# Transformer tower on one core: score rows of two heads in the two halves of the partitions, row maxima taken over two PSUM banks at a time

## Chip, core and metric

The kernel runs on one core of a Trainium2 chip. The metric is the device time of one execution in microseconds; less is better. PE is the matrix engine, DVE the vector engine, ACT the scalar engine, POOL GpSimd, SP the engine that issues the DMAs. PSUM has eight banks of 512 fp32 numbers in each of the 128 partitions.

## The reference, cut to what matters

Four sequences of 512 tokens go through a token mixer, an attention block with 16 heads of width 16, and a feed-forward block. The part that the change touches is the softmax over the scores:

```python
h = _L0_tok_ref(x, ...)                      # one-hot, Toeplitz mix, causal product
qkv = einsum('bne,fe->bnf', _layernorm(h), qkv_w) + qkv_b
scores = einsum('bnhd,bmhd->bhnm', q, k) / sqrt(16)
attn = softmax(scores, axis=-1)
out = einsum('bhnm,bmhd->bnhd', attn, v)     # then out_w, residual, feed-forward
```

All is fp32. The kernel gets fp32 accuracy from faster fp32r products by splitting each operand in a high and a low part and summing three products.

## The kernel before

The sequences are worked one after the other in a loop of PE, DVE, ACT, POOL and SP programs that are written out by hand and meet only at semaphores. While the attention of sequence b runs, the token part of sequence b+1 is done in its gaps, so that each turn of the loop starts with the queries and keys of its own sequence ready. Sequences are counted from 0 here; the last one, 3, has no next one to do work for.

The heads are in four groups of four. For a head, `k_stack` and `q_stack` hold the split parts of keys and queries stacked on the partitions (three slots of 16 rows: high, low, high against high, high, low), so one matmul gives the full product. The split parts are brought there by DMA: three transfers for the keys and three for the queries of a group (`k_rows`, `q_rows`). The scores are computed twice:

- `scores_for_max(n)`, line 895, makes one 128x512 block of the scores of one head, and DVE reduces it to row maxima (`max_of`, line 615). There are 64 such blocks for a sequence, 16 (`MG`) for a group. When a group is reduced, `turn_max` transposes the maxima, ACT and DVE split them, and `stack_max` has SP write them as two more rows into `q_stack`, at partitions 96 and 97 (two DMAs).
- `scoresT_block(s, i)`, line 943, makes the transposed block with the maximum subtracted (98 rows), and ACT takes the exponential into `probs` (line 449). Four of them, i = 0 to 3, are a step s; there are 16 steps. `weigh_values(s-1)`, line 956, multiplies step s-1's exponentials with the values: four products in four column quarters of PE.

`LEAD` score blocks are done before the first step, the others one by one between the transposed blocks. Since a queue is worked in order, a wait of PE for a bank holds all that stands behind it. The blocks for the maxima turn through three banks (4 to 6, later 3 to 5). The transposed ones turn through banks 0 to 2: block n waits until exponential n-3 is done. From block 44 (`WIDE`) on they turn through five banks. The next sequence's token products (`qg_product` line 812, `ev_product` line 829, `mix_product` line 820) stand between the score blocks ahead of step 0, and its `att_product` in steps 10 to 13. `turn_out` (line 967) transposes a finished group.

SP issues, for each sequence: stacks of groups 0 and 1 (12 transfers, the moment their parts are ready), four stores of the previous sequence's output, the next token indices, stacks of group 2, the maxima of groups 0 and 1, a wait for 16 transposed blocks, stacks of group 3 (its place in the stacks is that of group 0, since `SLOTS` is 3), the maxima of groups 2 and 3.

## Time and profile before

| what | us |
|---|---|
| device time, median of 3 runs | 543.95 |
| lowest and highest of the runs | 540.07, 544.83 |
| span of the profiled execution, first to last instruction | 542.1 |
| median less that span (what lies around it) | 1.85 |
| PE, DVE, ACT busy in the span | 471.8, 350.1, 278.0 |

The trace shows instructions inside the span. The two numbers are from different executions; the 1.85 us between them are taken as what start and end cost. The last attention phase lies at 427 to 495 us, the one of sequence 1 at 182 to 252 us.

### The profile page before, as it was taken

The page shows a single profiled execution, that of the slowest core. Times are in us where ns is not written, and L with a number is a line of the kernel's source. Part 1 is how long each engine was busy: PE and PEld are TensorE (multiplying, and loading weights), DVE is VectorE, ACT ScalarE, POOL GpSimd, SP SyncE. Part 2 cuts the span into 40 slices and gives each one's busy share as a digit, 9 for nine tenths or more (in the row PEclk, how much of TensorE's full clock was granted, in tenths as well). Part 3 has the DMA queues.
Part 4 walks back from the last instruction along what each step waited for, and adds up shares of the span by engine and source line. Part 5 has one row for each costly group of instructions (what it writes and reads, how often), then busy time and mean ns, then how long its engine had stood idle before and what let it go on. Part 6 is the DMA issues. An engine that isn't in the chain of part 4 may idle for free.

```text
span 542.1 us, 7894 instructions
## 1 busy us (share of the span) xinstructions
PE 471.8 (87%) x2520; PEld 324.1 (60%) x2520; DVE 350.1 (65%) x697; ACT 278.0 (51%) x505; POOL 77.2 (14%) x80
## 2 busy tenths in 40 slices
PE   4837899999799799999799799999799799997696
PEld 2735664455589564555689564555689555543586
DVE  3364696752787598752787688752687696732672
ACT  2311345676475246667465247666465115686372
POOL 3830000000240010000241020000242020000250
PEclk9877688999899999999899999999899957999799
DMA  7005903104001932104001942204000940304001
GB/s 224 0 1 75 119 2 48 15 1 157 1 1 32 161 41 42 18 1 155 0 0 24 156 53 36 24 1 155 0 0 18 144 54 23 39 1 156 1 1 39
DMA packets 15411, 27.40 MB, mean 51 GB/s; under 512 B 3232, under 2 KB 7200, under 8 KB 14368
## 3 DMA queue, kind: packets, MB, share of 16 engines
q1 hardware_dynamic: 15392, 27.16, 26.3%
q8 instruction: 10, 0.16, 0.1%
q14 instruction: 9, 0.07, 0.1%
HBM read 12.21 MB, written 2.10 MB: 26 GB/s over the span
## 4 chain that ended last, share of the span: by engine, by line
PE 62%; DVE 15%; DMA 9%; SPq 4%; issue 4%; ACT 4%; DVEq 1%; POOL 0%; ACTq 0%; POOLq 0%
PE bank L943 12%; PE bank L796 12%; PE bank L895 10%; PE bank L956 9%; DMA q_stack<-qk_l 8%; PE bank L1107 7%; DVE row_max L615 3%; PE bank L867 3%; SPq L248 2%; DVE probs L729 2%; PE bank L812 2%; DVE probs L720 2%; PE bank L1033 2%; SPq L253 2%; PE bank L829 2%
## 5 line engine op out<-in xcount | busy, mean ns | idle before, releaser
L615 DVE TENSOR_REDUCE row_max<-bank 128x1 f32<-128x512 f32 x256 | 160.6, 681 | 37.0 <-PE bank L895 36.9
L449 ACT ACTIVATE probs<-bank 128x512 f32<-128x512 f32 x256 | 139.1, 600 | 69.9 <-PE bank L943 69.3
L895 PE MATMUL bank<-k_stack,q_stack 80*128 80x512 f32 x256 | 113.0, 466 | 19.3 <-DMA q_stack<-qk_l 11.5
L943 PE MATMUL bank<-q_stack,k_stack 98*128 98x512 f32 x256 | 104.9, 442 | 0.6 <-DVE xT_l L556 0.5
L943 PEld LDWEIGHTS bank<-q_stack,k_stack 98*128 98x128 f32 x256 | 48.0, 197 | 61.0 <-ACT probs L449 39.0
L895 PEld LDWEIGHTS bank<-k_stack,q_stack 80*128 80x128 f32 x256 | 53.0, 210 | 48.1 <-DVE row_max L615 25.0
L956 PE MATMUL bank<-probs,v_ext 128*32 128x512 f32 x512 | 69.9, 619 | 2.7 <-ACT probs L449 2.7
L345 POOL TENSOR_TENSOR rstd<-var_eps,minus_half 128x4 f32<-128x4 f32 (+2 forms) x12 | 13.0, 1087 | 329.8 <-DVE var_eps L582 329.8
L1107 PE MATMUL bank<-pool_a,hidT_h 128*128 128x256 f32 x256 | 47.6, 286 | 2.9 <-DVE hidT_l L773 2.8
L796 PE MATMUL bank<-xT_h,pool_a 128*128 128x512 f32 x128 | 43.3, 394 | 2.8 <-POOL pool_a L363 2.8
L1107 PEld LDWEIGHTS bank<-pool_a,hidT_h 128*128 128x128 f32 x256 | 40.4, 191 | 6.4 <-issue 4.3
L593 DVE TENSOR_TENSOR xT_l<-bank,xT_h 128x512 fp32r<-128x512 f32 x24 | 16.3, 691 | 38.6 <-ACT xT_h L407 38.6
L1107 PE MATMUL bank<-pool_a,hidT_l 128*128 128x256 f32 x128 | 36.2, 283 | 0.0
L412 ACT ACTIVATE qk_h<-bank,qk_bias 128x512 fp32r<-128x512 f32 x16 | 11.0, 688 | 45.4 <-PE bank L796 45.4
L773 DVE TENSOR_TENSOR hidT_l<-probs,hidT_h 128x512 fp32r<-128x512 f32 x32 | 26.6, 841 | 11.6 <-ACT hidT_h L492 11.6
L498 ACT ACTIVATE probs<-bank,b_col 128x512 f32<-128x512 f32 x32 | 21.9, 684 | 17.8 <-PE bank L796 16.3
L796 PEld LDWEIGHTS bank<-xT_h,pool_a 128*128 128x128 f32 x128 | 24.1, 189 | 8.0 <-issue 3.5
L363 POOL TENSOR_TENSOR pool_a<-probs,pool_a 128x512 fp32r<-128x512 f32 x16 | 23.9, 1494 | 34.8 <-ACT pool_a L479 34.8
L492 ACT ACTIVATE hidT_h<-probs 128x512 fp32r<-128x512 f32 x32 | 20.1, 629 | 14.9 <-PE bank L1107 14.9
L599 DVE SCALAR_TENSOR_TENSOR qk_l<-bank,qk_bias,qk_h 128x512 fp32r<-128x512 f32 x16 | 12.0, 751 | 22.2 <-ACT qk_h L412 22.2
L796 PE MATMUL bank<-xT_l,pool_a 128*128 128x512 f32 x64 | 25.2, 393 | 0.0
L1107 PEld LDWEIGHTS bank<-pool_a,hidT_l 128*128 128x128 f32 x128 | 24.4, 191 | 0.0
(128 smaller groups left out, 718.2 us busy)
## 6 DMA issues: line engine op xcount, KB each, us to landing
k_stack<-qk_h SPq DMA_DIRECT2D x32, 128.0 KB, 4.3
q_stack<-qk_h SPq DMA_DIRECT2D x32, 128.0 KB, 5.3
probs<-in_w1T_dram SPq DMA_DIRECT2D x4, 1024.0 KB, 4.8
probs<-in_w2T_dram SPq DMA_DIRECT2D x4, 1024.0 KB, 4.8
k_stack<-qk_l SPq DMA_DIRECT2D x16, 128.0 KB, 3.9
q_stack<-qk_l SPq DMA_DIRECT2D x16, 128.0 KB, 5.7
out_dram<-h SPq DMA_DIRECT2D x16, 128.0 KB, 6.8
idx_row<-in_idx_dram SPq DMA_DIRECT2D x5, 256.0 KB, 7.3
```

Source lines behind the costliest of these rows:

```text
L363: pool.tensor_tensor(w1_now[1][:, :, cols], w1_full[:, :, cols], f32(w1_now[0][:, :, cols]), ALU.subtract).then_inc(S["w1_l"], 1)
L449: act.activation(probs_ring[:, s % PROBS, i, :], bank[scoresT_bank(n)], ACT.Exp, scale=float(HD) ** -0.5).then_inc(S["exped"], 1)
L492: act.activation(hidT[0][:, k % RING, :], gelu[:, k % GELUS, :], ACT.Copy).then_inc(S["hid_h"], 1)
L498: act.activation(gelu[:, k % GELUS, :], bank[UP[k % 4]], ACT.Gelu, bias=b1_col[:, k:k + 1])\
L593: dve.tensor_tensor(xT[1][:, j, :], bank[TURN[n][j]], f32(xT[0][:, j, :]), ALU.subtract).then_inc(S["xT_l"], 1)
L615: dve.reduce_max(row_max[:, g % 2, at:at + 1], bank[max_bank(n)], axis=AX.X)\
L773: dve.tensor_tensor(hidT[1][:, k % RING, :], gelu[:, k % GELUS, :], f32(hidT[0][:, k % RING, :]), ALU.subtract).then_inc(S["hid_l"], 1)
L796: last = pe.matmul(out, lhs(a, k), rhs(c, k), start=(n == 0), stop=(n == len(passes) - 1))
L895: pe.matmul(bank[max_bank(n)], q_stack[0:80, g % SLOTS, at + P * i:at + P * (i + 1)], k_stack[0:80, g % SLOTS, at:at + T], start=True, sto ...
L943: pe.matmul(bank[scoresT_bank(n)], k_stack[0:STK, g % SLOTS, T * i + P * kb:T * i + P * (kb + 1)], q_stack[0:STK, g % SLOTS, T * i:T * (i ...
L956: last = pe.matmul(bank[6][VW * i:VW * (i + 1), :], v_ext[:, kb, GH * g + i, :], probs_ring[:, s % PROBS, i, :], start=(kb == 0), stop=(kb ...
L1107: last = pe.matmul(bank[SUM[i]][:, 0:D], hidT[a][:, k % RING, P * i:P * (i + 1)], w2_now[c][:, k, :], start=(k == 0 and n == 0), stop=(k = ...
```

## The change

The stacks of a group are laid out anew. Heads 0 and 2 of a group have their rows in partitions 0 to 49, heads 1 and 3 in partitions 64 to 113, two heads wide instead of four (`HALF`, `par`). Each place holds 48 rows of parts, and two rows of maxima right behind them. All four groups have a place of their own, so the wait for 16 transposed blocks is gone. Each stack transfer becomes two of half the size; the two transfers of maxima become four.

`scores_for_max(m)` makes the blocks of two heads with two matmuls of 48 rows, one from each half of the partitions, into two adjacent banks, and one reduction of 1024 columns takes both maxima. There are 32 such pairs. They turn through two pairs of banks (2, 3 and 4, 5; one of the first uses 6, 7). The transposed scores have 50 rows, alternate between the halves, and turn through banks 0 and 1 until block 44: block n waits for exponential n-2. The next sequence's `qg` and `ev` products also use banks 0 and 1 only. In a step the order on PE is now two transposed blocks, a pair, two transposed blocks, a pair, the weighing.

```diff
+HALF = 64
+QKROWS = 3 * HD
+STK = QKROWS + 2
+MP = MG // 2
+LEAD = MP + 4
+EARLY = 2
...
+        k_stack = sb("k_stack", [P, NG, 2 * T], F32R)
+        q_stack = sb("q_stack", [P, NG, 2 * T], F32R)
...
-        QG, EV, MIX = (0, 1, 2, 3), (0, 1, 2, 3), (0, 1)
+        QG, EV, MIX = (0, 1, 0, 1), (0, 1, 0, 1), (0, 1)
...
-        def max_bank(n):
+        def max_bank(m):
-            return (4 if n < LEAD else 3) + n % 3
+            return 6 if m == 1 else 2 if m % 2 else 4
         def scoresT_bank(n):
-            return n % 3 if n < WIDE else (2, 0, 1, 3, 5)[(n - WIDE) % 5]
+            return n % 2 if n < WIDE else (2, 3, 5, 0, 1)[(n - WIDE) % 5]
...
             def k_rows(g):
                 for slot, part in enumerate((0, 1, 0)):
-                    sp.dma_start(f32(k_stack[HD * slot:HD * (slot + 1), g % SLOTS, :]),
-                                 f32(qk[part][GR * (g % 2):GR * (g % 2 + 1), 2 + g // 2, :])).then_inc(stack_in[g], 16)
+                    for par in range(2):
+                        row, src = HALF * par + HD * slot, slice(GR * (g % 2) + par, GR * (g % 2 + 1), 2)
+                        sp.dma_start(f32(k_stack[row:row + HD, g, :]),
+                                     f32(qk[part][src, 2 + g // 2, :])).then_inc(stack_in[g], 16)
...
                 stack_max(0)
-                stack_max(1)
-                wait("scoresT", MG)
                 k_rows(3)
                 q_rows(3)
+                stack_max(1)
                 stack_max(2)
...
-                dve.reduce_max(row_max[:, g % 2, at:at + 1], bank[max_bank(n)], axis=AX.X)\
+                dve.reduce_max(row_max[:, g % 2, at::MP], psum[:, first:first + 2 * T].rearrange("p (a n) -> p a n", a=2),
+                               axis=AX.X).then_inc(S["reduced"], 1)
...
+                at = T * j
+                for par in range(2):
+                    rows = slice(HALF * par, HALF * par + QKROWS)
+                    last = pe.matmul(bank[max_bank(m) + par], q_stack[rows, g, at + P * i:at + P * (i + 1)],
+                                     k_stack[rows, g, at:at + T], start=True, stop=True)
+                last.then_inc(S["scores"], 1)
...
-                    if n >= 3:
-                        wait("exped", n - 2 if n < WIDE + 3 else n - 4)
+                    if 2 <= n < WIDE:
+                        wait("exped", n - 1)
+                    elif n >= WIDE + 3:
+                        wait("exped", n - 4)
...
                     for i in range(GH):
                         scoresT_block(s, i)
-                        more_scores(1)
+                        if i % 2:
+                            more_scores(1)
```

What this does to PE's queue in a step of the attention loop. Before, each transposed block (line 943) is followed by a block for the maxima (line 895); here are blocks 5 to 7 and the first weighing:

```order
L943 MATMUL bank2<-q_stack,k_stack 128x512 [waits exped]
L191 REGISTER_ALU
L895 MATMUL bank5<-k_stack,q_stack 128x512 [waits reduced]
L943 MATMUL bank0<-q_stack,k_stack 128x512 [waits exped]
L191 REGISTER_ALU
L895 MATMUL bank3<-k_stack,q_stack 128x512 [waits reduced]
L943 MATMUL bank1<-q_stack,k_stack 128x512 [waits exped]
L191 REGISTER_ALU
L895 MATMUL bank4<-k_stack,q_stack 128x512 [waits reduced]
L956 MATMUL bank6<-probs,v_ext 32x512 [waits exped,reduced]
```

After, at the same place (line 958 is the transposed block, 907 the pair, 969 the weighing):

```order
L958 MATMUL psum<-q_stack,k_stack 128x512 [waits exped]
L191 REGISTER_ALU
L958 MATMUL psum<-q_stack,k_stack 128x512 [waits exped]
L191 REGISTER_ALU
L907 MATMUL psum<-k_stack,q_stack 128x512 [waits reduced]
L907 MATMUL psum<-k_stack,q_stack 128x512
L969 MATMUL psum<-probs,v_ext 32x512 [waits exped]
```

Both blocks ahead of the last pair of a step are now behind their own wait for an exponential, and the pair and the weighing are behind them.

SP's queue from the stacks of group 2 on, before:

```order
L248 DMA k_stack<-qk_h 16x4x512 [waits qk_l,qk_h]
L248 DMA k_stack<-qk_l 16x4x512
L248 DMA k_stack<-qk_h 16x4x512
L253 DMA q_stack<-qk_h 16x4x512 x2
L253 DMA q_stack<-qk_l 16x4x512
L191 REGISTER_ALU
L278 DMA q_stack<-neg_max_h 1x16x128 [waits max_l,max_h]
L278 DMA q_stack<-neg_max_l 1x16x128
```

and after:

```order
L250 DMA k_stack<-qk_h 16x2x512 [waits qk_l,qk_h]
L250 DMA k_stack<-qk_h 16x2x512
L250 DMA k_stack<-qk_l 16x2x512 x2
L250 DMA k_stack<-qk_h 16x2x512 x2
L257 DMA q_stack<-qk_h 16x2x512 x4
L257 DMA q_stack<-qk_l 16x2x512 x2
L191 REGISTER_ALU
L284 DMA q_stack<-neg_max_h 1x8x128 [waits max_l,max_h]
L284 DMA q_stack<-neg_max_h 1x8x128
L284 DMA q_stack<-neg_max_l 1x8x128 x2
```

The maxima of group 0, which step 0 needs, stand behind 12 issues of group 2's stacks where 6 stood, and are 4 issues where they were 2.

## Rows read from the trace of the kernel before

**Rows 1.** The page, section 4: shares of the chain, by engine.

```profile
PE 62%; DVE 15%; DMA 9%; SPq 4%; issue 4%; ACT 4%; DVEq 1%; POOL 0%; ACTq 0%; POOLq 0%
```

**Rows 2.** The page, section 5: four costliest groups; columns: work, busy us, mean ns, idle before.

```profile
L615 DVE TENSOR_REDUCE row_max<-bank 128x1 f32<-128x512 f32 x256 | 160.6, 681 | 37.0 <-PE bank L895 36.9
L449 ACT ACTIVATE probs<-bank 128x512 f32<-128x512 f32 x256 | 139.1, 600 | 69.9 <-PE bank L943 69.3
L895 PE MATMUL bank<-k_stack,q_stack 80*128 80x512 f32 x256 | 113.0, 466 | 19.3 <-DMA q_stack<-qk_l 11.5
L943 PE MATMUL bank<-q_stack,k_stack 98*128 98x512 f32 x256 | 104.9, 442 | 0.6 <-DVE xT_l L556 0.5
```

**Rows 3.** Timeline of PE, sequence 1, one step: start us, us, engine, line, work, count.

```profile
212.14 1.06 PE L956 MATMUL bank<-probs,v_ext 128*32 128x512 f32 x8
213.14 0.50 PE L943 MATMUL bank<-q_stack,k_stack 98*128 98x512 f32 x1
213.48 0.40 PE L895 MATMUL bank<-k_stack,q_stack 80*128 80x512 f32 x1
...
214.89 0.39 PE L895 MATMUL bank<-k_stack,q_stack 80*128 80x512 f32 x1
215.21 1.06 PE L956 MATMUL bank<-probs,v_ext 128*32 128x512 f32 x8
...
218.18 0.60 PE L967 MATMUL bank<-one_r,attT 128*128 128x128 f32 x4
```

**Rows 4.** Timelines of ACT and DVE, the same steps; idle time and its end in brackets.

```profile
213.76 2.06 ACT L449 ACTIVATE probs<-bank 128x512 f32<-128x512 f32 x4 [1.01 <-PE bank L943]
...
217.32 0.59 ACT L455 ACTIVATE attT<-bank 128x512 f32<-128x512 f32 x1
...
213.92 2.48 DVE L615 TENSOR_REDUCE row_max<-bank 128x1 f32<-128x512 f32 x4 [0.59 <-PE bank L895]
```

**Rows 5.** Timelines of ACT and PE where PE waited for an exponential, sequence 1.

```profile
249.75 2.32 ACT L449 ACTIVATE probs<-bank 128x512 f32<-128x512 f32 x4 [0.26 <-PE bank L943]
...
252.12 1.06 PE L956 MATMUL bank<-probs,v_ext 128*32 128x512 f32 x8 [0.69 <-ACT probs L449]
```

**Rows 6.** Timelines of PE and ACT, sequence 3, first weighing, low clock.

```profile
450.21 0.63 PE L895 MATMUL bank<-k_stack,q_stack 80*128 80x512 f32 x1
450.77 1.94 PE L956 MATMUL bank<-probs,v_ext 128*32 128x512 f32 x8
452.64 0.80 PE L943 MATMUL bank<-q_stack,k_stack 98*128 98x512 f32 x1
...
453.47 1.14 ACT L449 ACTIVATE probs<-bank 128x512 f32<-128x512 f32 x2 [2.42 <-PE bank L943]
```

**Rows 7.** Windows, PE: stretch, us, busy (instructions), granted clock, DMA share, GB/s.

```profile
447.00:450.00 3.00, 3.00 (x9) 0.50 0.00 0
454.00:457.00 3.00, 3.00 (x17) 1.00 0.00 0
```

**Rows 8.** Timeline of SP's DMA issues and, last, PE's first transposed scores of sequence 3.

```profile
172.41 0.60 SPq L248 DMA_DIRECT2D k_stack<-qk_h  x1
...
179.93 0.60 SPq L253 DMA_DIRECT2D q_stack<-qk_l  x1
...
417.82 0.61 SPq L248 DMA_DIRECT2D k_stack<-qk_h  x1
...
441.74 0.59 SPq L278 DMA_DIRECT2D q_stack<-neg_max_l  x1
...
443.65 0.79 PE L943 MATMUL bank<-q_stack,k_stack 98*128 98x512 f32 x1
```

**Rows 9.** Timeline of PE, sequence 1: first transposed scores, first and tenth weighing.

```profile
200.76 0.50 PE L943 MATMUL bank<-q_stack,k_stack 98*128 98x512 f32 x1 [0.17 <-DVE xT_l L556]
...
205.88 1.06 PE L956 MATMUL bank<-probs,v_ext 128*32 128x512 f32 x8
...
236.07 1.07 PE L956 MATMUL bank<-probs,v_ext 128*32 128x512 f32 x8
```

More of the change, by code:

```diff
@@ L138, in tower_kernel @@
         wstage = probs[:, :]
-        def pb(name, shape):
-            return ctx.enter_context(nc.psum_tensor(name, shape, F32))
-        bank = [pb(f"bank{n}", [P, T])[:, :] for n in range(8)]
-        QG, EV, MIX = (0, 1, 2, 3), (0, 1, 2, 3), (0, 1)
+        psum = ctx.enter_context(nc.psum_tensor("psum", [P, 8 * T], F32))
+        bank = [psum[:, T * n:T * (n + 1)] for n in range(8)]
+        QG, EV, MIX = (0, 1, 0, 1), (0, 1, 0, 1), (0, 1)
         ATT_FIRST, TOK_FIRST = (2, 3, 0, 1), (2, 3, 0, 1)
@@ L277, in stack_max @@
                     for part in range(2):
-                        sp.dma_start(f32(q_stack[MAXROW + part:MAXROW + part + 1, g % SLOTS, :]),
-                                     f32(neg_max[part][:, g % 2, :])).then_inc(max_in[g], 16)
+                        for par in range(2):
+                            row = HALF * par + QKROWS + part
+                            sp.dma_start(f32(q_stack[row:row + 1, g, :]),
+                                         f32(neg_max[part][MG // 2 * par:MG // 2 * (par + 1), g % 2, :]))\
+                                .then_inc(max_in[g], 16)
                 if more:
@@ L621, in values_and_maxima @@
                     values(wait, i)
-                for n in range(EARLY):
-                    if n in QK_AT:
-                        qk_low(wait, 2 + QK_AT.index(n))
-                    max_of(wait, n)
+                for m in range(EARLY):
+                    qk_low(wait, 2 + m)
+                    max_of(wait, m)
             first = seq_waits(dve, 0)
@@ L668, in normalise @@
                         .then_inc(S["att_out"], 1)
-                for n in range(EARLY, MG + 5):
-                    max_of(wait, n)
-                    if n == MG + 1:
+                for m in range(EARLY, LEAD - 1):
+                    max_of(wait, m)
+                    if m == MP:
                         max_low(0)
-                    if more and n >= MG + 3:
-                        mix_low(wait_next, n - MG - 3)
-                for n in range(MG + 5, NG * MG):
-                    max_of(wait, n)
-                    if n % MG == 2 and n > 2 * MG:
-                        max_low(n // MG - 1)
-                    if n == 3 * MG - 1:
+                    if more and m > MP:
+                        mix_low(wait_next, m - MP - 1)
+                for m in range(LEAD - 1, NG * MP):
+                    max_of(wait, m)
+                    if m % MP == 1 and m > 2 * MP:
+                        max_low(m // MP - 1)
+                    if m == 3 * MP - 1:
                         normalise(0)
@@ L807, in _, with qg_product @@
                 last.then_inc(g_made, 1)
-            def qg_product(j, part):
+            def qg_product(wait, j, part):
+                if j:
+                    wait("qg_made", part + 1)
                 for k in range(ND):
@@ L825, in ev_product @@
             def ev_product(wait, i):
-                wait("qg_made", i + 1)
+                if i < 2:
+                    wait("qg_made", i + 3)
+                else:
+                    wait("ev_made", i - 1)
                 for part in range(2):
@@ L850, in _ @@
                 for part in range(2):
-                    qg_product(j, part)
+                    qg_product(first, j, part)
             for i in range(NT):
@@ L937, in scoresT_block @@
                     if kb == 0 and i == 0:
-                        pe.wait_ge(max_in[g], b * 32 + 32)
-                    if n >= 3:
-                        wait("exped", n - 2 if n < WIDE + 3 else n - 4)
+                        pe.wait_ge(max_in[g], b * 64 + 64)
+                    if 2 <= n < WIDE:
+                        wait("exped", n - 1)
+                    elif n >= WIDE + 3:
+                        wait("exped", n - 4)
                     if n == WIDE:
-                        wait("reduced", NG * MG)
-                    pe.matmul(bank[scoresT_bank(n)], k_stack[0:STK, g % SLOTS, T * i + P * kb:T * i + P * (kb + 1)],
-                              q_stack[0:STK, g % SLOTS, T * i:T * (i + 1)], start=True, stop=True)\
+                        wait("reduced", NG * MP)
+                    at, rows = T * (i // 2), slice(HALF * (i % 2), HALF * (i % 2) + STK)
+                    pe.matmul(bank[scoresT_bank(n)], k_stack[rows, g, at + P * kb:at + P * (kb + 1)],
+                              q_stack[rows, g, at:at + T], start=True, stop=True)\
                         .then_inc(S["scoresT"], 1)
@@ L968, in turn_out @@
                     last.then_inc(S["att_turned"], 1)
-                left = iter(range(EARLY, NG * MG))
+                left = iter(range(EARLY, NG * MP))
                 def more_scores(count):
-                    for n in islice(left, count):
-                        scores_for_max(b, 0, n)
+                    for m in islice(left, count):
+                        scores_for_max(b, 0, m)
                 if more:
```

85 lines of the change are left out of this document (36 added, 49 removed).

## Prediction

> **What bounds the kernel now.** I read the chain of waits first: PE has 62% of it [rows 1]. Then the costliest groups [rows 2]. The reductions and the exponentials idle because PE has not delivered (36.9 and 69.3 us), while the transposed blocks hardly idle at all (0.6 us). So in the attention phases PE's queue sets the pace and the other two follow. The timeline of one step shows how [rows 3]: weighing at 212.14, eight matmuls of 512 columns from 213.14 on, the next weighing at 215.21, a step of 3.07 us. From it I take: 1.00 from a weighing to the next matmul, 0.34 from that to the one behind it, (214.89 - 213.48) / 6 = 0.235 between later ones, 0.32 from the last to the weighing. ACT does its four exponentials in 2.06 and idles 1.01; DVE does four reductions in 2.48 and idles 0.59 [rows 4]. One exponential is 0.60 long [rows 2], so four follow at (2.06 - 0.60) / 3 = 0.49; reductions follow at (2.48 - 0.68) / 3 = 0.60. A block that starts at 213.14 has its exponential start at 213.76: 0.62. Where PE waited for ACT it started 0.05 after the exponential's end (249.75 + 2.32 = 252.07, start 252.12) [rows 5].
>
> The sum below is made against the profiled execution, span 542.1; the runs' median is 1.85 above it, which the change doesn't touch, so differences are added to 543.95.
>
> **Two banks for the transposed blocks: the main term.** Before, a block waits for the exponential three blocks back, which is always done. After, it waits for the one two back, and a pair and the weighing stand behind it in PE's queue. I follow one step from a weighing's start. First block at 1.00. Its exponential starts 0.62 later and ends after 0.60; the second one ends 0.49 after it. The fourth block needs the second exponential's bank: start 0.05 after that. The pair behind it: its second matmul 0.34 later, if the two halves run at once. The weighing 0.32 behind. Sum 1.00 + 0.62 + 0.60 + 0.49 + 0.05 + 0.34 + 0.32 = 3.42 for a step that takes 3.07 now. All terms are latencies, none gets shorter with half the rows. PE's own work in it shrinks to 4 x 0.235 + 1.00, and DVE's to two reductions. A reduction of 1024 columns isn't in the trace: between 0.60 and 2 x 0.60; I take 1.15, since of 681 ns most must be columns. 2.3 a step, no bound here.
>
> From the first weighing to the tenth, sequence 1 takes 236.07 - 205.88 = 30.19 [rows 9]; the others 30.2 to 31.6, the longest in sequence 0, where one weighing is at low clock. After: 9 x 3.42 = 30.8. In two of these steps ACT copies a finished group between first and second exponential, which now lies on the path (0.48, from 217.32 on [rows 4]), and PE transposes it (218.18 to the weighing at 218.72, 0.54 [rows 3]): +2.0. Then the maxima. Those of group 1 are turned after the first pair of step 2, but split by DVE only behind the second pair's reduction, some 5.0 after the first weighing; four issues instead of two take 1.8 to the last one's start, and landing 1.9 (441.74 to 443.65 [rows 8]): 8.7, while step 4 wants them at 2 x 3.42 + 1.00 = 7.8. So 0.9 of waiting, for groups 1 and 2 alike. Sum 34.6, 4.4 more than now, in sequence 0 3.0 more: **+16.2** at full clock. The removed wait for 16 transposed blocks is in the 30.19 already: a share of the 11.5 us in which line 895 waited for `q_stack` [rows 2], so it is not counted again. Steps from block 44 on keep their five banks: no difference.
>
> **The opening** (first block to first weighing) is 5.12 in sequences 1 and 2 [rows 9], 7.12 in sequence 3, where the clock is low (443.65 to 450.77 [rows 6, 8]), and between these in sequence 0. After, blocks 2k and 2k+1 wait for a trip of 0.05 + 0.62 + 0.60 = 1.27: 0.62 + 0.49 + 0.60 + 2 x 1.27 + 0.05 + 0.34 + 0.32 = 4.96. Four reductions of 1.15 fit beside. That is -3.8 in all at full clock; at low clock some 6.0 each, **0**.
>
> **SP's queue ahead of step 0.** 12 issues take 172.41 to 179.93, about 0.65 each [rows 8], near 0.6 of it whatever is moved, since the 8 KB maxima take 0.59 too. I price half-size transfers the same; the lower end is half. After, the last issue of the maxima is the 45th (24 stacks, 4 stores, indices, 12 stacks, 4): 172.41 + 44 x 0.65 = 201.0, landed at 202.9, against the first block at 200.76: +2.1 in sequences 1 and 2. In sequence 3 (no indices) 417.82 + 43 x 0.65 + 1.9 = 447.7 against 443.65: +4.0. In sequence 0 nothing is stored, DVE stays last, and 12 reductions for 24 give about -1. Sum **+7.2**. Lower end: halves at half the price would leave DVE last everywhere, about -4.
>
> **Clock.** At low clock the weighing is 1.87, exponentials start 0.83 after a block, and a weighing comes 0.56 behind the last matmul [rows 6]: 1.87 + 0.83 + 0.60 + 0.49 + 0.05 + 2 x 0.235 + 0.56 = 4.87 a step instead of 3.42. Would it be low? Between 447 and 450 PE ran matmuls of 98 and 80 rows without a gap, at a granted clock of 0.50; by 454, after the first weighing, it was 1.00 [rows 7]. So even unbroken matmuls of few rows left it at the lower of its two levels (1.2 of 2.4 GHz), and the weighing, which fills all rows, came before the rise. After the change these matmuls have 48 and 50 rows and PE waits for a third of the step, so I expect the phase to begin low and to rise during the first weighings. I take the opening and two weighings of each sequence: 2 x 1.45 x 4 = 11.6; with the slower steps group 1's maxima are in time (-3.6). **+8.0**, and the opening's -3.8 is lost. Ends: 0 weighings and all nine.
>
> Sum: 16.2 + 0 + 7.2 + 8.0 = +31.4, **575 us**. With the clock high throughout 16.2 - 3.8 + 7.2 = +19.6, 564; with four low weighings 587. The first stacks (PE waits for them already) come some 0.5 later, inside SP's term. Pool's start-up fills are one instead of two, hidden: stacks are not wanted before 45 us. The `qg` and `ev` products on two banks wait for ACT's copies of 0.6, beside a reduction of 1.15: hidden while DVE or SP is last there.
>
> **Pages beside it.** The weighing shows tiles at work: eight records of 512 columns in 1.06 us [rows 3]. The Trainium skill (TensorE: Matmul & The Clock Gate, Part 3: Packing small matmuls) says that matmuls in different row groups run at the same time, so a pair would cost one; no row tiles are in this trace. By that rule the 3.42 stands; by the other bound a pair costs 0.235 more. Against the change speaks a rule of Perfetto Trace Analysis (Optimizing Tensor Performance, Matmuls) of the Trainium skill: independent groups should rotate through PSUM banks so that evacuation overlaps the next matmuls. ACT's idle 1.01 a step shows that three banks were enough; by the rule two would be the cause of the loss above.
>
> **Rivals.**
> - The clock stays low until the full-row `att_product`s of step 10. For it: the back-to-back stretch at 0.50. Against: it rose at a weighing. Nine steps at 4.87 plus 2 x 1.5 are 46.8, +16.6 a sequence (15.2 in sequence 0), 65 in all, with SP 616 us.
> - The halves don't overlap: one matmul of 0.235 more in some 11 steps of four sequences, +10, 586.
> - Faster: the round trip doesn't hold PE, the busy sums decide. Then a step is DVE's 2 x 1.15 and 0.25 of small work, 2.55; nine steps with turn-outs 24.0, -6.2 a sequence (-7.6 in sequence 0), -26; with -3.8 and +7.2 that is 521. For it: ACT and DVE together idle 1.6 a step and PE loses 0.94 of work. Against: every term of the trip is read from rows. It decides from a step under 2.9 on.
> - Nearly the same: steps of 3.42 at full clock, but half-size issues so cheap that SP and the maxima are never late: 16.2 - 7.2 - 3.8 = +5, 549.
>
> **Chances.** Forecast (564 to 587) 0.5; low clock to step 10 0.17; no overlap 0.1; faster 0.13; nearly the same 0.1. A measurement of this kernel tells about 1% from no change. The range leaves out the faster case and the end of the low-clock one: 541 to 613. Faster by over 1% 0.13, within 1% 0.10, slower 0.77.
>
> **What would show it.** Weighings 3.4 apart, with ACT idle before the first exponential and PE idle until the second one's end; a wait of PE for the maxima's DMA ahead of steps 0, 4 and 8; granted clock 0.5 at the start of each attention phase; the matmuls of a pair starting together. Wrong if weighings are under 3.1 apart, if SP issues half-size transfers in 0.3, or if the clock is high from step 0.

## Result and profile after

| | before | after |
|---|---|---|
| median of 4 runs | 542.29 us (540.07 to 544.83) | 619.77 us (618.52 to 622.97) |
| profiled execution's span | 542.1 us | 617.9 us |
| mean granted clock | 0.928 | 0.798 |
| PE's share of the chain | 62% [rows 1] | 58%, with SP's queue at 15% instead of 4% |

The ratio is 1.1447, interval 1.1385 to 1.1509: the change costs 77 us. The forecast was 575, the range ended at 613; the low-clock rival said 616.

The page's chain, by engine, answers to [rows 1]:

```profile
PE 58%; SPq 15%; DVE 11%; ACT 7%; issue 5%; DMA 3%; DVEq 0%; POOL 0%; ACTq 0%; POOLq 0%
```

The costliest groups of the page after answer to [rows 2]: columns are work, busy us, mean ns, idle time before and who ended it.

```profile
L619 DVE TENSOR_REDUCE row_max<-psum 128x2 f32<-128x1024 f32 x128 | 154.3, 1222 | 106.8 <-PE psum L907 106.7
L454 ACT ACTIVATE probs<-psum 128x512 f32<-128x512 f32 x256 | 139.6, 598 | 144.4 <-PE psum L958 143.8
L958 PE MATMUL psum<-q_stack,k_stack 50*128 50x512 f32 x256 | 111.5, 662 | 30.0 <-DMA q_stack<-neg_max_l 18.6
L907 PE MATMUL psum<-k_stack,q_stack 48*128 48x512 f32 x256 | 96.3, 610 | 16.8 <-DMA q_stack<-qk_l 11.8
```

The same 256 matmuls of 512 columns now take 662 ns on the average instead of 442, although they use half the rows. DVE's and ACT's own work is nearly as before (154.3 and 139.6 us). ACT's idle time has doubled (69.9 to 144.4) and DVE's has almost tripled (37.0 to 106.8): both wait for PE. What PE does in a step shows its timeline; the first block is sequence 0, the second sequence 1.

```profile
110.14 1.07 PE L969 MATMUL psum<-probs,v_ext 128*32 128x512 f32 x8
111.14 0.50 PE L958 MATMUL psum<-q_stack,k_stack 50*128 50x512 f32 x2
111.48 0.40 PE L907 MATMUL psum<-k_stack,q_stack 48*128 48x512 f32 x2
112.40 0.99 PE L958 MATMUL psum<-q_stack,k_stack 50*128 50x512 f32 x2 [0.52 <-ACT probs L454]
112.97 0.65 PE L907 MATMUL psum<-k_stack,q_stack 48*128 48x512 f32 x2
113.56 1.07 PE L969 MATMUL psum<-probs,v_ext 128*32 128x512 f32 x8
...
236.42 1.93 PE L969 MATMUL psum<-probs,v_ext 128*32 128x512 f32 x8
238.29 0.79 PE L958 MATMUL psum<-q_stack,k_stack 50*128 50x512 f32 x2
238.88 0.63 PE L907 MATMUL psum<-k_stack,q_stack 48*128 48x512 f32 x2
239.84 1.28 PE L958 MATMUL psum<-q_stack,k_stack 50*128 50x512 f32 x2 [0.34 <-ACT probs L454]
240.43 1.12 PE L907 MATMUL psum<-k_stack,q_stack 48*128 48x512 f32 x2
241.48 1.08 PE L969 MATMUL psum<-probs,v_ext 128*32 128x512 f32 x4
```

At full clock the step is 113.56 - 110.14 = 3.42 us, the forecast to the hundredth, with PE idle until the exponential has freed a bank (0.52). The pair at 111.48 takes 0.40 for two matmuls, no more than one of [rows 3]: the halves do run together. In sequence 1 the same step takes 241.48 - 236.42 = 5.06. Most steps are of that kind: of the 36 between first and tenth weighings only two, one in sequence 0 and one in sequence 3, ran whole at full clock. Two windows over sequence 1's steps, before and after; the columns are stretch, us, PE busy, the other engines' busy times, granted clock, DMA share and GB/s:

```profile
206.00:236.00 30.00, 29.38 (x157) 15.65 (x155) 23.19 (x43) 19.34 (x41) 0.00 (x0) 1.00 0.20 27
```

```profile
226.38:272.00 45.62, 43.22 (x149) 13.95 (x148) 22.39 (x23) 18.93 (x37) 0.00 (x0) 0.50 0.02 5
```

PE is busy for 95% of that time after the change and is granted 1.2 of its 2.4 GHz throughout. The window leaves out the end of the ninth step, in which the clock rose to 1.00. From the timelines, the four sequences cut at the same marks (first k transfer, first transposed block, first weighing, tenth weighing):

| stretch, sum of four sequences | before | after | difference | forecast |
|---|---|---|---|---|
| first k transfer to first transposed block | 112.4 | 119.5 | +7.2 | +7.2 |
| from there to the first weighing | 23.6 | 24.0 | +0.4 | 0 |
| first to tenth weighing | 122.3 | 187.3 | +65.0 | +16.2 + 8.0 |
| tenth to sixteenth weighing | 62.3 | 62.0 | -0.2 | 0 |
| start of the kernel to first k transfer | 45.6 | 49.4 | +3.8 | 0 |

So one stretch holds the miss. SP's issues in sequence 1, against [rows 8]:

```profile
189.37 1.26 SPq L250 DMA_DIRECT2D k_stack<-qk_h  x2
...
197.87 1.23 SPq L250 DMA_DIRECT2D k_stack<-qk_h  x2
...
216.64 1.43 SPq L284 DMA_DIRECT2D q_stack<-neg_max_h  x2
218.11 1.31 SPq L284 DMA_DIRECT2D q_stack<-neg_max_l  x2
...
220.61 0.50 PE L958 MATMUL psum<-q_stack,k_stack 50*128 50x512 f32 x2 [4.29 <-DMA q_stack<-neg_max_l]
```

A transfer of half the size costs SP the same, 1.23 for two, and PE waits 4.29 us for the last transfer of the maxima.

### The profile page after: what moved, and what is told of

Same layout as the page of the kernel before. It is cut to its first block, busy times and chain, and to the rows that moved or that the text cites. A ratio compares the mean times of both kernels' runs of the same rounds, so it can differ in the third digit from the quotient of the medians.

```text
span 617.9 us, 7854 instructions
## 1 busy us (share of the span) xinstructions
PE 518.0 (84%) x2520; PEld 301.1 (49%) x2520; DVE 345.9 (56%) x569; ACT 278.8 (45%) x505; POOL 70.7 (11%) x79
## 4 chain that ended last, share of the span: by engine, by line
PE 58%; SPq 15%; DVE 11%; ACT 7%; issue 5%; DMA 3%; DVEq 0%; POOL 0%; ACTq 0%; POOLq 0%
PE psum L958 15%; PE psum L969 13%; PE psum L799 10%; PE psum L1119 6%; SPq L257 6%; SPq L250 6%; ACT probs L454 4%; PE psum L907 4%; PE psum L875 3%; SPq L284 2%; DMA q_stack<-neg_max_l 2%; PE psum L980 2%; DVE probs L732 2%; DVE probs L723 2%; PE psum L1045 1%
## 5 line engine op out<-in xcount | busy, mean ns | idle before, releaser
L619 DVE TENSOR_REDUCE row_max<-psum 128x2 f32<-128x1024 f32 x128 | 154.3, 1222 | 106.8 <-PE psum L907 106.7
L454 ACT ACTIVATE probs<-psum 128x512 f32<-128x512 f32 x256 | 139.6, 598 | 144.4 <-PE psum L958 143.8
L958 PE MATMUL psum<-q_stack,k_stack 50*128 50x512 f32 x256 | 111.5, 662 | 30.0 <-DMA q_stack<-neg_max_l 18.6
L958 PEld LDWEIGHTS psum<-q_stack,k_stack 50*128 50x128 f32 x256 | 44.3, 242 | 149.1 <-ACT probs L454 64.9
L907 PE MATMUL psum<-k_stack,q_stack 48*128 48x512 f32 x256 | 96.3, 610 | 16.8 <-DMA q_stack<-qk_l 11.8
L969 PE MATMUL psum<-probs,v_ext 128*32 128x512 f32 x512 | 95.9, 832 | 2.9 <-ACT probs L454 2.9
L907 PEld LDWEIGHTS psum<-k_stack,q_stack 48*128 48x128 f32 x256 | 40.4, 269 | 31.3 <-DMA q_stack<-qk_l 13.5
L1119 PE MATMUL psum<-pool_a,hidT_h 128*128 128x256 f32 x256 | 47.6, 285 | 2.9 <-DVE hidT_l L776 2.8
L799 PE MATMUL psum<-xT_h,pool_a 128*128 128x512 f32 x128 | 43.2, 393 | 2.8 <-POOL pool_a L368 2.7
L1119 PEld LDWEIGHTS psum<-pool_a,hidT_h 128*128 128x128 f32 x256 | 40.4, 191 | 6.4 <-issue 4.3
L503 ACT ACTIVATE probs<-psum,b_col 128x512 f32<-128x512 f32 x32 | 21.9, 684 | 17.7 <-PE psum L799 16.2
```

What stands on the lines that cost most here:

```text
L454: act.activation(probs_ring[:, s % PROBS, i, :], bank[scoresT_bank(n)], ACT.Exp, scale=float(HD) ** -0.5).then_inc(S["exped"], 1)
L503: act.activation(gelu[:, k % GELUS, :], bank[UP[k % 4]], ACT.Gelu, bias=b1_col[:, k:k + 1])\
L619: dve.reduce_max(row_max[:, g % 2, at::MP], psum[:, first:first + 2 * T].rearrange("p (a n) -> p a n", a=2), axis=AX.X).then_inc(S["reduce ...
L799: last = pe.matmul(out, lhs(a, k), rhs(c, k), start=(n == 0), stop=(n == len(passes) - 1))
L907: last = pe.matmul(bank[max_bank(m) + par], q_stack[rows, g, at + P * i:at + P * (i + 1)], k_stack[rows, g, at:at + T], start=True, stop=True)
L958: pe.matmul(bank[scoresT_bank(n)], k_stack[rows, g, at + P * kb:at + P * (kb + 1)], q_stack[rows, g, at:at + T], start=True, stop=True)\
```

## Experiments

Theory A: the granted clock follows how many rows of the array the matmuls use; low clock is the large part of the loss, the waits the small one. Rival B: the waits make the loss, and the clock falls because PE waits. Times are medians, ratios against the kernel before on the same chip (541.2 to 542.9 us in all comparisons).

### Two banks alone, rows alone, and full-row work added

**e1_two_banks.** Edit on the kernel before:

```diff
-            return n % 3 if n < WIDE else (2, 0, 1, 3, 5)[(n - WIDE) % 5]
+            return n % 2 if n < WIDE else (2, 0, 1, 3, 5)[(n - WIDE) % 5]
-                    if n >= 3:
-                        wait("exped", n - 2 if n < WIDE + 3 else n - 4)
+                    if n >= 2:
+                        wait("exped", n - 1 if n < WIDE else n - 2 if n < WIDE + 3 else n - 4)
```

> The kernel before, with two banks instead of three for the transposed scores until block 44, and nothing else changed (98 and 80 rows, single maxima in three banks). Both theories say that a step grows from 3.07 us at full clock by the round trip over ACT. Theory A (the round trip is small, the low granted clock is the large part of the loss): the granted clock stays at 1.00 in the steps and the time rises by 10 to 20 us, to 552 to 562. Rival B (the waits alone make the loss, the clock is a symptom of an idle PE): as the waits are those of the kernel after, the step should come near its 5.06 and the time near 600, with the clock falling to 0.5.

Measured: 555.96 us, ratio 1.0235 (1.0159 to 1.0311), mean clock 0.924. The wait that rival B blames was there in the steps up to block 44 (plain ones take 3.3 to 3.4 at full clock), and neither the clock nor most of the time followed.

**e2_fewer_rows.** Edit: `q_stack[0:80, ...]` and `k_stack[0:80, ...]` in the matmuls for the maxima become `[0:48, ...]`.

> The kernel before, with the matmuls for the maxima on 48 rows instead of 80; the rows left out are zeros in q_stack, so the output is the same and each matmul takes the same time at the same clock. No wait, bank or transfer differs. Theory A (the granted clock follows how many rows the matmuls use): some stretch of the attention phase falls to 0.50 and the time rises by 5 to 40 us. Rival B (rows don't matter to the clock): 542 us within 1%, clock as before (mean 0.928).

Measured: 733.98 us, ratio 1.3500 (1.3413 to 1.3588), mean clock 0.722, far beyond theory A's 5 to 40. PE's timeline shows a second effect:

```profile
282.86 0.80 PE L943 MATMUL bank<-q_stack,k_stack 98*128 98x512 f32 x1
283.59 0.79 PE L895 MATMUL bank<-k_stack,q_stack 48*128 48x512 f32 x1
284.31 0.80 PE L943 MATMUL bank<-q_stack,k_stack 98*128 98x512 f32 x1
285.03 0.79 PE L895 MATMUL bank<-k_stack,q_stack 48*128 48x512 f32 x1
```

Neighbours start 0.72 us apart instead of the 0.43 of the low clock. Matmuls of 98 and of 48 rows in turn do not overlap. The Trainium skill (TensorEngine Tiling (Array Packing), Key Properties) states that a change of tiling mode, not of the tile alone, drains TensorE; the trace agrees, with 0.29 us more between neighbours here. So this run couldn't tell rows from mode changes, and e5_rows_full_height was made for it.

**e3_two_fillers.** Edit on the kernel after, ahead of the first pair of each step, into the bank that the pair overwrites:

```diff
+                for _ in range(extra):
+                    pe.matmul(bank[max_bank(m)], wqkvT[0][:, 0, 0:P], wqkvT[0][:, 1, 0:T], start=True, stop=True)
```

> The kernel after, with two more matmuls per step, on all 128 rows and 512 columns, ahead of the first pair of maxima, into the bank that this pair overwrites at once; the output is the same. PE idles about 0.9 us there in a step at full clock, so two of 0.235 us hide. Theory A (low clock from few rows): the added full-row work lifts the clock in the steps to 1.00, a step falls from 5.06 towards 3.4 and the time falls from 620 to 565 to 590. Rival B (PE waits, or the clock is not moved by this): a step grows by 0 to 0.9 us and the time is 620 to 650.

Measured: 597.42 us, ratio 1.0998 (1.0908 to 1.1089), clock 0.882. More work on PE, 22 us less time, but not down to the 565 to 590 expected. PE in sequence 1:

```profile
223.56 1.06 PE L971 MATMUL psum<-probs,v_ext 128*32 128x512 f32 x8
...
226.97 1.06 PE L971 MATMUL psum<-probs,v_ext 128*32 128x512 f32 x8
229.44 0.60 PE L960 MATMUL psum<-q_stack,k_stack 50*128 50x512 f32 x2 [1.41 <-DMA q_stack<-neg_max_l]
...
232.24 1.94 PE L971 MATMUL psum<-probs,v_ext 128*32 128x512 f32 x8
```

A step is 3.41 with both fillers in it. Then PE waits 1.41 for the maxima of group 1, my term of 0.9, and the weighing behind that wait takes 1.94 again, so the fillers did not keep the clock up through it.

**e4_rows_in_halves.** The kernel before with the layout and the half-size transfers of after, `scores_for_max` and `scoresT_block` on `rows = slice(HALF * par, ...)`, three banks and single maxima kept.

> The kernel before, with its stacks in the layout of the kernel after (48 and 50 rows, heads in the partitions' halves, twelve half-size transfers a group), but three banks for the transposed scores and single maxima in three banks as before. Theory A: the clock is 0.50 in the opening and the steps, a step takes 4.3 to 4.9 us instead of 3.07, and the time is 585 to 610: the layout alone brings most of the loss. Rival B (the two banks bring it): clock as before, 542 to 552 us, the difference SP's longer queue.

Measured: 632.06 us, ratio 1.1665 (1.1598 to 1.1732), clock 0.758. No two-bank wait is in it, and it is the slowest of the first four but one: its plain steps take 4.7 at clock 0.50 with PE not idle in them, and the four rows of nine steps take 168.8 in sum against 122.3 before. So the layout alone, with three banks, costs 46 us there. One step of sequence 1, from weighing to weighing:

```profile
244.58 1.94 PE L965 MATMUL bank<-probs,v_ext 128*32 128x512 f32 x8
...
249.30 1.93 PE L965 MATMUL bank<-probs,v_ext 128*32 128x512 f32 x8
```

The time is above the upper end of 610, and the stretch from the first k transfer to the first transposed block is where: it takes 39 to 41 us in the first three sequences, against 28 to 30. There single maxima of 48 rows alternate with full-row products, and the clock is low for much of it (0.68 on the average in sequence 1).

**e5_rows_full_height.** Edit: `MAXROW = 96` becomes 66 and the maxima's matmuls read rows `0:66`.

> The kernel before, with 66 rows instead of 80 in the matmuls for the maxima and 68 instead of 98 in the transposed ones (the maxima stand in rows 66 and 67; all rows left out were zeros against ones, the output is the same). Unlike the run with 48 rows, every matmul still needs over 64 rows, so none changes the height of the array in use against its neighbour; waits, banks, transfers and matmul counts don't differ from before. Theory A (rows in use, by themselves, pull the granted clock down): stretches of the attention phases at 0.50, time 560 to 610. Rival C (the low clock of the 48-row run came from alternating heights, which leave PE waiting in every matmul): 542 us within 1%.

Measured: 603.36 us, its runs spread from 581.57 to 608.83, so no ratio is given. The fastest is 7% above the kernel before, at a mean clock of 0.856; the profiled one took 608.82, at 0.806. Two windows of the profiled run inside sequence 1's steps:

```profile
232.00:238.00 6.00, 6.00 (x19) 3.01 (x18) 3.07 (x6) 2.72 (x5) 0.00 (x0) 0.50 0.01 3
...
257.00:261.00 4.00, 4.00 (x24) 2.10 (x26) 3.41 (x7) 2.98 (x7) 0.00 (x0) 1.00 0.01 2
```

PE has no idle time in either, and neighbours in the low stretch start 0.43 apart, so nothing drains. Waits, banks and transfers are those of before. Only zero rows were left out, and the low stretches grew: rival C falls, and B has nothing left to explain this with. But the second window shows the same rows at 1.00 once the clock had risen, and in the kernel before 80 and 98 rows stood at 0.50 for a while [rows 7]. So theory A holds in a weaker form: with fewer rows in use the clock stays low for longer. The row count alone does not fix it.

### More fillers, and SP's order

**e6_fillers_throughout.** The same edit with two matmuls also ahead of each pair of the opening.

> The kernel after, with two full-row matmuls of 512 columns ahead of every pair of the opening (and of the two pairs before it), and ahead of the first pair of each step; the output is the same. Theory A: the clock is near 1.00 in opening and steps, steps are 3.4, and the time is 560 to 580, near what the waits alone cost. If the time stays at 590 or more with the clock at 1.00, waits cost more than theory A says; if the clock is low although PE is given this work, theory A falls.

Measured: 595.54 us, ratio 1.0957 (1.0893 to 1.1020), clock 0.917. Above the 560 to 580 expected and hardly better than e3: the steps and the opening took 9 us less in sum (159.2 to 156.9 and 29.6 to 23.0), and the stretch ahead of the first transposed block took as much more (119.7 to 129.0), as fillers lie on PE's path there.

**e7_maxima_ahead_of_q.** `stack_max(0)` between `k_rows(2)` and `q_rows(2)` on the kernel after.

> The kernel after, with the stores of group 0's maxima issued ahead of the six q transfers of group 2 on SP's queue instead of behind them. In the trace of after these maxima were ready 2.2 us before SP came to them and the first transposed block waited 4.29 us. If SP's longer queue is a term of its own, the first transposed block comes 2.2 us sooner in sequences 1 and 2, and the time falls by 5 to 9 us, to 611 to 615. If something else is late next, it stays at 618 to 621.

Measured: 605.10 us, ratio 1.1180 (1.1114 to 1.1246): 14.7 less than after, twice what was expected. PE's wait for the maxima shrank from 4.29 to 2.17 in sequence 1. From the first k transfer to the first transposed block the four sequences gained 7.4, as expected; the steps gained 9.5 more, with more of them at full clock. (These sums are from the profiled execution, 600.47 us, the fastest of the four.)

**e8_fillers_and_order.** Both, with a third filler in the first pair and one ahead of the second.

> The kernel after with the fillers throughout (three ahead of the first pair of a step, one ahead of its second, two in the opening) and the maxima's stores ahead of the q transfers. Theory A: clock near 1.00 in all attention phases, steps of 3.4 to 3.7 (the filler ahead of the second pair lies on the path), time 555 to 580. If PE's own queue becomes the bound, it is above the run with two fillers.

Measured: 604.46 us, ratio 1.1136 (1.1083 to 1.1189), against the 555 to 580 expected. In sequences 0 to 2 the clock is 1.00 and plain steps take 4.0 to 4.2, not 3.4 to 3.7: the filler ahead of the second pair is on the path, and a group of fillers changes the tiling mode twice, which I take for the rest. Sequence 3 of the profiled run (615.12 us at a mean clock of 0.93, the longest of five; the others took 602.84 to 604.83) is another matter:

```profile
502.00:530.00 28.00, 28.00 (x89) 10.43 (x85) 10.35 (x11) 9.44 (x18) 0.00 (x0) 0.50 0.03 10
```

PE has no idle time and four full-row fillers in every step, and is still held at 0.50. So added full-row work makes a high clock likely, not certain.

### Filling the rows up

**e9_after_62_64_rows.** Edit on the kernel after, with `q_stack` zeroed once; no instruction more per step:

```diff
-QKROWS = 3 * HD
+QKROWS = HALF - 2
```

> The kernel after, with each half filled up: 62 rows instead of 48 in the matmuls for the maxima and 64 instead of 50 in the transposed ones (the rows added are zeros against ones, the maxima stand in rows 62 and 63). No wait, transfer or matmul is added. Theory A (rows in use set the granted clock): mean clock above 0.798, more steps of 3.4, time 575 to 610. If the loss had another cause that happens to go with few rows: 620 as before.

Measured: 585.83 us, ratio 1.0836 (1.0785 to 1.0886), clock 0.887. Zeros times ones in 14 more rows of each half take 34 us off, and the steps account for 33 of them (187.3 to 154.2). This is the direct test of the cause on the kernel after: same waits, same transfers, same matmuls, more rows. The nine steps of sequence 1, where the kernel after had 0.50:

```profile
216.68:254.67 37.99, 33.19 (x159) 11.45 (x158) 22.97 (x25) 20.09 (x40) 0.00 (x0) 0.85 0.02 6
```

The 154.2 are not yet the 138.5 of my sum at full clock (122.3 + 16.2).

**e10_before_126_128_rows.** `MAXROW = 126` on the kernel before, maxima on rows `0:MAXROW`.

> The kernel before, with 126 rows instead of 80 and 128 instead of 98, zeros against ones again. Theory A: the stretches at 0.50 before the first weighing of sequences 0 and 3 shrink or go, mean clock above 0.928, and the time falls by 2 to 8 us, to 534 to 541, faster than the kernel before. Rival: these stretches come from PE's waits ahead of them, and nothing changes (542).

Measured: 534.80 us, ratio 0.9880 (0.9834 to 0.9925). The low first weighings of sequences 0 and 3 [rows 6] are gone: their steps take 3.2 instead of 4.6 and 4.4, and sequence 3's opening took 5.93 instead of 7.12.

**e11_after_rows_and_order.** e9 with e7's order.

> The kernel after with 62 and 64 rows and group 0's maxima stored ahead of the q transfers of group 2. The order alone gave 14.7 us. If the two add up: 14 us below the run with the rows alone, 560 to 595; if the order gained through the clock (a shorter wait of PE), less than 5 below it.

Measured: 581.99 us, ratio 1.0736 (1.0688 to 1.0784): 3.8 below e9. By the expectation's rule most of the order's 14.7 had come through the clock.

**e12_halves_three_banks.** e4 with filled rows and e7's order; a single matmul for a maximum takes `half = HALF * ((n + 1) % 2)`.

> Halves with 62 and 64 rows and twelve half-size transfers a group, but three banks for the transposed scores and single maxima, each in the half that its neighbour on PE does not use, with the maxima stored ahead of q. Neighbours in different halves run together, so PE has 4 x 0.235 us less a step, and the trip over ACT with three banks is short. Theory A: if the clock holds, a step is 2.9 to 3.1 us and the time 540 to 555; if it falls in opening and steps, 575 to 610. It ran at 632 with 48 and 50 rows and equal halves.

Measured: 579.17 us, ratio 1.0703 (1.0656 to 1.0749), clock 0.855. At full clock a step takes 2.76 us (244.96 to 247.72), the shortest of all kernels, less than expected, and its four rows of nine steps take 127.9 in sum with low stretches in them. The stretch ahead of the first transposed block loses more: 145.6 against 112.4, with the clock at 0.50 for much of it.

### Waits and transfers by themselves

**e13_before_rows_and_fill.** Edit on e10, ahead of the wait for the first stacks:

```diff
+                if n == 0:
+                    seq_waits(pe, b, ahead)("qk_l", 1)
+                    for _ in range(8):
+                        pe.matmul(bank[max_bank(0)], wqkvT[0][:, 0, 0:P], wqkvT[0][:, 1, 0:T], start=True, stop=True)
```

> The kernel before with 126 and 128 rows (534.8 us) and eight full-row matmuls (1.9 us at full clock) in PE's wait for the first stacks of each sequence, 2.2 us long, into the bank that the first block for the maxima overwrites. If the low stretch of 424 to 441 us begins because PE stands idle there, the clock stays at 1.00 and the time is 526 to 532. If the few matmuls between DVE's reductions behind it pull it down, it stays at 533 to 538.

Measured: 532.24 us, ratio 0.9825 (0.9799 to 0.9851), at the edge between the two expectations. PE's wait there shrank from 2.2 to 0.34 and sequences 1 and 2 gained 1.8 each ahead of the first transposed block. The guess on sequence 3 was wrong: the clock is 0.51 from 424 to 436 still, with 126 rows in the matmuls. It costs nothing, since DVE is busy for 11.70 of these 12.00 us and sets the pace.

**e14_split_transfers.** e10 with every stack transfer cut in two (32 source rows to 8 target rows) and the maxima's likewise.

> The kernel before with 126 and 128 rows, and every transfer of the stacks and of the maxima split into two of half the size: twelve issues a group and four for the maxima, as in the kernel after, and nothing else of it. My term for SP's longer queue was +7.2 us, so 541 to 543; the rival is that SP's issues weigh more because everything behind them on the queue is late too (the order of two issues gave 14.7 us on the kernel after), 545 to 560.

Measured: 604.37 us, ratio 1.1183 (1.1140 to 1.1226): 70 us above e10 for transfers alone, far beyond both expectations. Two waits of PE in sequence 1 stand out:

```profile
193.85 0.80 PE L900 MATMUL bank<-k_stack,q_stack 126*128 126x512 f32 x1 [7.01 <-DMA q_stack<-qk_l]
...
244.42 0.77 PE L900 MATMUL bank<-k_stack,q_stack 126*128 126x512 f32 x1 [5.41 <-DMA q_stack<-qk_l]
```

First, the first block comes 13.9 us after the first k transfer (179.92), against 9.2 before and 199.84 - 189.37 = 10.5 in the kernel after: twelve issues too, but the last one landed 5.3 us after its issue's end, in the kernel after 2.0. The Trainium skill (DMA: Bandwidth & Descriptors, Why a DMA increments its semaphore by 16 and not by 1) states that a transfer uses the largest number of engines, up to 16, that divides the slowest dimension of both sides. By that rule I estimate 8 engines for 8 target rows and all 16 for the 16 of the kernel after; no run here shows it. Second, 5.41 for group 3, whose stacks this kernel sends only after 16 transposed blocks. The kernel after has no such wait, but that is not shown to be what saves it: e4 keeps the wait, with the half-size transfers of the kernel after, and PE's waits for these transfers differ. Who waited for whom, us in total, times, longest; e14, then e4:

```profile
PE bank L900 <- DMA q_stack<-qk_l: 48.4, 8, 7.0
```

```profile
PE bank L903 <- DMA q_stack<-qk_l: 11.5, 4, 3.2
```

In e4 all four are waits for a sequence's first stacks, none is in the steps. Its steps are longer than e14's, which hides part of it; what a step of 3.07 would show stays open.

**e15_three_banks_and_fill.** e12 with e13's edit.

> The version with halves of 62 and 64 rows, three banks and single maxima in opposite halves (579 us; its steps took 2.76 us where the clock was 1.00), with eight full-row matmuls in the wait for the first stacks. If the clock falls at that wait, the openings run at 1.00 and the time is 545 to 565; if it falls because half the columns' time is idle now, 570 to 580.

Measured: 569.77 us, ratio 1.0475 (1.0421 to 1.0529), clock 0.885: 9 us better, between the two expectations and nearest to the lower end of the second (570). All of it is ahead of the first transposed block (145.6 to 134.6).

**e16_after_rows_order_fill.** e11 with e13's edit and fillers, one ahead of each pair of the opening and two in a step.

> The kernel after with 62 and 64 rows, the maxima stored ahead of q (582 us), eight full-row matmuls in the wait for the first stacks, one ahead of each pair in the opening and two ahead of the first pair of a step. This is to show what the waits cost at a clock near 1.00: my sum says 564, less some 5 for the order, so 555 to 570 with a mean clock over 0.93. If the clock is high and the time 575 or more, the waits were priced too low.

Measured: 577.96 us, ratio 1.0653 (1.0608 to 1.0698), clock 0.922. Missed by 8: by the expectation's own rule, with the clock near what it asked, the waits were priced too low. The steps take 152.9 in sum, hardly less than e9's 154.2. Sequence 1 again:

```profile
222.34 1.07 PE L976 MATMUL psum<-probs,v_ext 128*32 128x512 f32 x8
224.83 0.60 PE L965 MATMUL psum<-q_stack,k_stack 64*128 64x512 f32 x2 [1.42 <-DMA q_stack<-neg_max_l]
...
227.24 1.92 PE L976 MATMUL psum<-probs,v_ext 128*32 128x512 f32 x8
```

As in e3, the late maxima cost 1.42 and a stretch at 1.2 GHz follows. In both runs the short wait is paid for twice. That the wait made the clock fall is read from the order of events alone.

**e18_two_banks_high_clock.** e1's edit on e13.

> The version of 532 us (the kernel before with 126 and 128 rows and matmuls in the wait for the first stacks), with two banks instead of three for the transposed scores until block 44. The clock is 1.00 in its steps. My sum for a step is 3.42 instead of 3.07 and 16.2 us in all with turn-outs and late maxima; two banks alone gave 13 us on the kernel before. So 545 to 549, steps of 3.42; if the trip was mis-sized it shows in the spacing of the weighings.

Measured: 543.10 us, ratio 1.0022 (0.9997 to 1.0048), against 532.2 without: two banks cost 10.9 at full clock. PE's timeline:

```profile
207.71 1.06 PE L960 MATMUL bank<-probs,v_ext 128*32 128x512 f32 x8
...
209.97 0.50 PE L947 MATMUL bank<-q_stack,k_stack 128*128 128x512 f32 x1
...
211.12 0.64 PE L960 MATMUL bank<-probs,v_ext 128*32 128x512 f32 x4
```

A step is 3.41, as priced; the third block starts 0.46 after the block ahead of it, not 0.23. Nine steps take 32.66, not 30.15; my 30.8 and 2.0 for the turn-outs are 32.8. It came out below the expected 545: the maxima, taken singly, are not late.

**e17_fill_before_mlp.** Eight more such matmuls into `bank[ODD]` ahead of `wait("h_normed", 1)`.

> The version of 532 us with eight more full-row matmuls in PE's wait of 2.4 us for the normalised rows ahead of the MLP, into the bank that the transposes there overwrite. The clock is 0.52 to 0.63 for some 6 us behind that wait. If it stays at 1.00, the products there are faster by 1 to 2 us a sequence: 525 to 530. If DVE and ACT set the time there, or the clock falls anyway: 531 to 534.

Measured: 532.18 us, ratio 0.9815 (0.9781 to 0.9850). The clock there rose from 0.63 and 0.52 to 1.00 and the mean to 0.970; the time is that of e13. So at these places the low clock cost nothing.

The versions e10, e13 and e17 beat both kernels; e13, at 532.24 us, is the simplest of the two best.

## Why the prediction missed

- **The step that failed is the clock's**: "so I expect the phase to begin low and to rise during the first weighings. I take the opening and two weighings of each sequence". It did begin low, but the weighings didn't lift it. In sequences 1 and 2 it stayed at 0.50 into the ninth step and rose just ahead of `att_product` (in sequence 1 it was 0.50 until 272.0 and 1.00 from 272.5; that product's first matmul starts at 272.35). In sequences 0 and 3 it rose in the fifth step and fell again in the seventh, at a wait of 1.05 and 1.49 for late maxima. The term of +8.0 had to be about +49.
- **What showed it.** e9 takes 33 of the steps' 65 us back with zero rows alone, and e4 has 46 of them without the two banks. The reasoning was at hand: [rows 7] show 98 and 80 rows without a gap at 0.50, and the change halves both. I took the rise in [rows 7] for the weighing's doing. It came with 80 and 98 rows around that weighing; with 48 and 50, and even with 66 and 68, the same weighing stood in step after step at 0.50 (e4, e5). I gave this case 0.17 and let the range end at 613. The rival's own sum of 65 came out as 65.0, partly by luck: its steps were priced too low, and fewer of them were low than it said.
- **The low-clock step** was priced at 4.87 and took 5.06: the exponential started 0.90 behind its block instead of 0.83, and from the bank's release to the next weighing it took 0.1 longer. Over at most nine steps of four sequences that is under 7 us.
- **The trip over two banks** was right: 3.42 forecast, 3.42 in the kernel after at full clock, and with nothing else changed 10.9 (e18) and 13 us (e1), against 9.0 of my 16.2 (the other 7.2 were for late maxima). The maxima were late by 1.42 instead of 0.9 where steps were short (e3, e16), an under-priced term, and hardly at low clock, as I had it.
- **SP's queue**, +7.2, came out as +7.2 (-1.4, +2.9, +2.2 and +3.5 in the four sequences, against -1, +2.1, +2.1 and +4.0): half-size transfers cost the same 0.61 to issue. But the size was right partly by luck. The starts of [rows 8] are 7.52 / 11 = 0.68 apart, not 0.65, and splitting in another way costs 70 us in e14. The halves of the kernel after land in 2.6 us where the whole transfers of before took 3.9 to 5.7 (pages, section 6), while e14's last one landed 5.3 after its issue's end. That was not in my sum.
- **The halves overlap**, so that rival falls (0.40 for a pair). The Trainium skill's rule (TensorE: Matmul & The Clock Gate, Part 3: Packing small matmuls) holds in this trace.
- **The opening** was right in sum (+0.4). The first k transfer, 3.8 us later after the start-up, I had at nothing. Over all kernels here it lies between 44.2 and 50.1, also where that part wasn't touched; what sets it stays open.
- **Faster** needed a trip that holds nobody; **nearly the same** needed free issues. Both fall with the rows above.

Not settled: how the 33 us that e16's steps lie above e13's divide between two banks (10, by e18), late maxima and low stretches; no run had the clock at 1.00 in all steps of the change's layout. What makes the clock fall and rise is known only in part: fewer rows kept it low longer (e5, e9), it often fell near a wait of PE, and it stood at 0.50 in e8 despite full-row fillers, at 0.51 in e13 with 126 rows.

## What to carry to other kernels

Before a layout that leaves rows of TensorE empty is priced, read the granted clock of the stretch that it changes: if matmuls of more rows without a gap already stand at 1.2 GHz there, give every step at that clock a large chance. Where a contraction has rows to spare, filling them with zeros against finite values added no time to a matmul here and can give the clock back: 34 us here in the kernel after, 7 in the kernel before. Put work that nobody needs only where PE waits anyway, never on its path.

## What the hardware showed beyond that

- **Busy isn't enough for the clock.** PE was busy 95 to 100% with 48 to 68 rows and was held at 0.50 (after, e4, e5), where the kernel before, with 80 and 98, ran nearly all of its steps at 1.00. Nor are rows enough: in e8 PE was busy for all of 28 us with full-row fillers in every step, at 0.50.
- **A change between matmuls of 48 and of 98 rows** costs 0.29 us at low clock (0.72 instead of 0.43 apart). In e2 that added to the rows' effect: 191 us in all for 32 zero rows left out.
- **The same bytes in half the engines' time.** The stacks' transfers read every other partition after the change and write 16 rows each, and the queue's share of the 16 engines' time halved. Page of after, then of e14, whose halves are read from neighbouring partitions and written to 8 rows (packets, MB, share; it was 26.3% before). Which of the two makes the difference isn't shown:

```profile
q1 hardware_dynamic: 16928, 27.17, 12.6%
```

```profile
q1 hardware_dynamic: 15392, 27.16, 21.4%
```

- **A reduction over two banks** of 1024 columns took 1.22 us, against 0.68 for 512: two at once save 2 x 0.68 - 1.22 = 0.14 us for each pair.
